# A message-passing layer: 13 of 403 edge blocks fetched row by row, the edge score made transposed, one-hots summed before the count

### What is the reference?

```python
h = relu(layernorm(x))                       # x: 12500 x 64
h0 = edge_attr @ W0 + b0                     # 412500 edges, 32 -> 64
g = gelu(gelu(h0) @ W1 + b1) @ W2 + b2
score = (h0 + g) @ W3 + b3                   # 412500 x 64
msg = h[src] * score                         # one row of 64 floats is fetched for every edge
sums = segment_sum(msg, dst, 12500)          # dst is sorted
cnt = segment_sum(ones, dst, 12500)
out = x + (sums / maximum(cnt, 1)) @ Wo + bo
```

### What does the change do?

Every 31st block, from block 29 on (29, 60, ..., 401), is a "spare" block: GpSimd gathers none of its rows. Each of its 1024 rows is fetched by a DMA of its own, 256 bytes, at an address that the issuing engine reads from the list of sources. Of a spare block's 1024 rows SyncE issues 608, spread at 20 rows for each block of the loop between its loads of edge attributes, and ScalarE issues 416, 7 behind each of its gelus. They land in two buffers of their own. The score is finished in the stacked layout (`mix`: two products of 512 columns), copied to SBUF by ScalarE with the bias (`keep_score`), and turned by four transposes (`last`). The attributes of two blocks now lie one above the other in the partitions, so that `first` is one product of 512 columns where it was two of 256. VectorE adds the 8 one-hot tiles to one (`sum_hot`), and the count is one product of 64 columns with no reduction behind it.

```diff
+PERIOD = 31
+SPARE_AT = PERIOD - 2
+SPARES = len(range(SPARE_AT, NB, PERIOD))
+SPARE_BUFS = 2
+LOADED = 32
+PARTS = BLOCK // LOADED
+Q = LOADED // TILES
+SP_PARTS = 19
+SP_ROWS = 20
+ACT_ROWS = 7
+ROW_BYTES = 4 * D
...
+        w_attr = sb("w_attr", [4 * DE, 2 * D])
+        w_in = sb("w_in", [4 * DE, P])
+        b_last = sb("b_last", [P, 1])
...
+        attr = sb("attr", [4 * DE, IN_RING // 2, HALF])
+        score_t = sb("score_t", [P, 2, HALF])
...
+        def is_spare(s):
+
+            return s % PERIOD == SPARE_AT
+
+        def place(b):
+
+            return b - (b + PERIOD - 1 - SPARE_AT) // PERIOD
+
...
+            sp.wait_ge(spare_at_ready, 1)
+            sp.wait_ge(h_out, 32 * LN_STEPS)
+
+            def spare_part(k, q):
+
+                if q == 0 and k >= SPARE_BUFS:
+                    sp.wait_ge(msg_done, (k - SPARE_BUFS) * PERIOD + SPARE_AT + 1)
+                _, at = nc.values_load_multi_w_load_instructions(
+                    spare_idx[q:q + 1, k, :], engines=(mybir.EngineType.SP,),
+                    min_val=0, max_val=(N - 1) * ROW_BYTES,
+                    skip_runtime_bounds_check_because="a source is a node, and the DMA checks its bounds")
+                for r in range(LOADED):
+                    p, t = q * Q + r // TILES, r % TILES
+                    sp.dma_start(spare_bytes[p:p + 1, k % SPARE_BUFS, t, :],
+                                 h_bytes[bass.ds(at[r], ROW_BYTES)].unsqueeze(0)).then_inc(spare_in[k], 16)
+
+            parts = [(k, q) for k in range(SPARES) for q in range(SP_PARTS)]
+            parts_done = [0]
+
+            def spare_rows(b):
+
+                while parts_done[0] < len(parts) and (parts_done[0] + 1) * LOADED <= (b + 2) * SP_ROWS:
+                    spare_part(*parts[parts_done[0]])
+                    parts_done[0] += 1
+
+            for b in range(1, NB, 2):
+                spare_rows(b)
+                if b + IN_RING - 1 < NB:
+                    sp.wait_ge(score_done, b + 1)
+                    load_attr(b + IN_RING - 1)
 
             for half in range(2):
                 k0, k1 = half * len(groups) // 2, (half + 1) * len(groups) // 2
@@ -335,11 +398,13 @@
...
             def gather(b, s, table):
-                slot = s % G_RING
+                if is_spare(s):
+                    return
+                slot = place(s) % G_RING
                 if s < IDX_FIRST and s % IDX_GROUP == 0:
                     pool.wait_ge(idx_in[s // IDX_GROUP], 16)
                 if s >= IDX_FIRST and (s - IDX_FIRST) % P == 0:
@@ -364,14 +429,16 @@
...
-                gather_ahead(b, b)
+            ringed = [b for b in range(NB) if not is_spare(b)]
+
+            def gather_ahead(n):
+
+                pool.wait_ge(msg_done, ringed[n - G_RING] + 1)
+                pool.wait_ge(score_done, ringed[n - LAG] + 1)
+                gather(ringed[n], ringed[n], h_dram)
+
+            for n in range(G_RING, len(ringed)):
+                gather_ahead(n)
 
...
+            def keep_score(b, s):
+
+                act.wait_ge(mixed, b + 1)
+                act.activation(score_t[:, s % 2, :], ps_h1[s % 2][:, :], ACT.Identity, bias=b_last[:, :]
+                               ).then_inc(kept, 1)
 
...
+            act.wait_ge(spare_at_ready, 1)
+            act.wait_ge(h_out, 32 * LN_STEPS)
+            rows_ahead = [(k, q, r) for k in range(SPARES) for q in range(SP_PARTS, PARTS) for r in range(LOADED)]
+            at = []
+
+            def spare_rows(first_row):
+
+                for k, q, r in rows_ahead[first_row:first_row + ACT_ROWS]:
+                    if r == 0:
+                        if q == SP_PARTS and k >= SPARE_BUFS:
+                            act.wait_ge(msg_done, (k - SPARE_BUFS) * PERIOD + SPARE_AT + 1)
+                        _, at[:] = nc.values_load_multi_w_load_instructions(
+                            spare_idx[q:q + 1, k, :], engines=(mybir.EngineType.Activation,),
+                            min_val=0, max_val=(N - 1) * ROW_BYTES,
+                            skip_runtime_bounds_check_because="a source is a node, and the DMA checks its bounds")
+                    p, t = q * Q + r // TILES, r % TILES
+                    act.dma_start(spare_bytes[p:p + 1, k % SPARE_BUFS, t, :],
+                                  h_bytes[bass.ds(at[r], ROW_BYTES)].unsqueeze(0)).then_inc(spare_in[k], 16)
+
             for b in range(2, NB):
+                keep_score(b - 1, b - 1)
                 gelu_second(b, b)
+                spare_rows((b - 2) * 2 * ACT_ROWS)
                 if b + 2 < NB:
                     gelu_first(b + 2, b + 2)
+                spare_rows((b - 2) * 2 * ACT_ROWS + ACT_ROWS)
+            keep_score(NB - 1, NB - 1)
...
             def first(b, s):
                 if s % 2 == 0:
-                    pe.wait_ge(attr_in[s // 2 % (IN_RING // 2)], uses(b, IN_RING) * 32)
-                for j in range(2):
-                    mm = pe.matmul(ps_h0[s % 2][:, j * 2 * P:(j + 1) * 2 * P], w_in[:, j, :],
-                                   attr[:, s % IN_RING, :, :].rearrange("p k e -> p (k e)"),
-                                   start=(j == 0), stop=(j == 1), skip_group_check=True)
-                mm.then_inc(h0_done, 1)
+                    pe.wait_ge(attr_in[s // 2 % (IN_RING // 2)], uses(b, IN_RING) * 16)
+                o = s % 2
+                pe.matmul(ps_h0[s % 2][:, :], w_in[o * 2 * DE:(o + 1) * 2 * DE, :],
+                          attr[o * 2 * DE:(o + 1) * 2 * DE, s // 2 % (IN_RING // 2), :], start=True, stop=True
+                          ).then_inc(h0_done, 1)
 
             def second(b, s):
 
                 pe.wait_ge(g1_done, b + 1)
+                if s >= 2:
+                    pe.wait_ge(kept, b - 1)
                 pe.matmul(ps_h1[s % 2][:, :], w1, g1[:, s % 2, :], start=True, stop=True
                           ).then_inc(h1_done, 1)
 
+            def mix(b, s):
+
+                pe.wait_ge(g2_done, b + 1)
+                o = s % 2
+                pe.matmul(ps_h1[s % 2][:, :], w_attr[o * 2 * DE:(o + 1) * 2 * DE, :],
+                          attr[o * 2 * DE:(o + 1) * 2 * DE, s // 2 % (IN_RING // 2), :],
+                          start=True, stop=False, skip_group_check=True)
+                pe.matmul(ps_h1[s % 2][:, :], w_gelu[:, :], g2[:, s % 2, :],
+                          start=False, stop=True, skip_group_check=True).then_inc(mixed, 1)
+
             def last(b, s):
+
                 if s >= 2:
                     pe.wait_ge(msg_done, b - 1)
-                pe.matmul(ps_s[s % 2][:, :], one_row.to_broadcast([1, P]),
-                          b_last[0:1, :, :].rearrange("p t d -> p (t d)"), start=True, stop=False,
-                          skip_group_check=True)
-                for k in range(2):
-                    four = ps_s[s % 2][:, :].rearrange("p (j k c) -> p k j c", j=2, k=2)[:, k, :, :]
-                    pe.matmul(four, attr[:, s % IN_RING, k, :],
-                              w_attr[:, :].rearrange("p (j c) -> p j c", j=2), start=False, stop=False, skip_group_check=True)
-                pe.wait_ge(g2_done, b + 1)
+                pe.wait_ge(kept, b + 1)
                 for j in range(TILES // 2):
-                    mm = pe.matmul(ps_s[s % 2][:, j * 2 * D:(j + 1) * 2 * D],
-                                   g2[:, s % 2, j * P:(j + 1) * P], w_gelu[:, :], start=False,
-                                   stop=(j == TILES // 2 - 1), skip_group_check=True)
+                    mm = pe.matmul(ps_s[s % 2][:, j * P:(j + 1) * P], score_t[:, s % 2, j * P:(j + 1) * P],
+                                   diag[:, :], start=(j == 0), stop=(j == TILES // 2 - 1),
+                                   is_transpose=True, skip_group_check=True)
                 mm.then_inc(score_done, 1)
 
             def sums(b, s, window, k):
@@ -515,12 +614,8 @@
                               msg[:, s % 2, t:t + m, :].rearrange("p t d -> p (t d)"),
                               hot[:, k, t:t + m, :].rearrange("p t n -> p (t n)"),
                               start=(t == 0), stop=(t + m >= n), skip_group_check=True)
-                for q in range(2):
-                    m = min(TILES // 2, n - q * (TILES // 2)) * WIN
-                    at = q * TILES // 2 * WIN
-                    last = pe.matmul(window[D:DC, CNT:CNT + m], ones_b[:, :],
-                                     hot_b[:, k, 2 * at + 1:2 * (at + m):2],
-                                     start=(q == 0), stop=(q == 1), skip_group_check=True)
+                last = pe.matmul(window[D:DC, CNT:CNT + WIN], ones_b[:, :], hot_sum_b[:, k, 1:2 * WIN:2],
+                                 start=True, stop=True, skip_group_check=True)
                 return last
 
...
 
                 def step(b, s):
+                    mix(b - 1, s - 1)
                     second(b, s)
                     first(b + 2, s + 2)
                     summed(b - 3, s - 3)
@@ -602,9 +699,11 @@
 
             def finish(summed):
...
```

(106 more changed lines are left out.)

29 lines of the change are left out of this document (9 added, 20 removed).

### Where does the old version spend its time?

One profiled execution on the slowest core, in us unless ns is written; L12 is line 12 of the kernel. 1 busy time (PEld: TensorE's weight loads), 2 busy tenths in 40 slices (PEclk: granted clock), 3 DMA queues, 4 the chain that ended last, 5 costly groups with the idle time before them and its releaser, 6 DMA issues.

```text
span 4043.4 us, 34896 instructions
## 1 busy us (share of the span) xinstructions
PE 3273.0 (81%) x12356; PEld 2155.4 (53%) x12357; DVE 1092.2 (27%) x2573; ACT 584.8 (14%) x838; POOL 3045.8 (75%) x3229
## 2 busy tenths in 40 slices
PE   4988888888888788888888888888888888888879
PEld 2755555555555555555555555555555555555557
DVE  7422222222222222222222222222222222222234
ACT  3211111111111111111111111111111111111111
POOL 7777777777777777777777777777777777777776
PEclk8987777777777777777777777777777777777777
DMA  6211111111111111111111111111111111111112
GB/s 160 45 42 40 39 39 39 39 39 39 39 39 41 41 39 39 40 39 40 39 39 39 39 39 39 39 39 39 40 41 39 40 39 39 39 39 39 40 37 60
DMA packets 169539, 174.68 MB, mean 43 GB/s; under 512 B 63905, under 2 KB 115618, under 8 KB 169088
## 3 DMA queue, kind: packets, MB, share of 16 engines
q0 software_dynamic: 103136, 105.82, 13.9%
q1 hardware_dynamic: 65704, 64.90, 5.5%
q10 hardware_dynamic: 616, 3.20, 0.2%
HBM read 167.28 MB, written 6.40 MB: 43 GB/s over the span
## 4 chain that ended last, share of the span: by engine, by line
POOL 73%; issue 23%; PE 3%; DVE 0%; DMA 0%; POOLq 0%; ACT 0%; DVEq 0%
POOL rows L349 73%; PE ps_h1a L556 0%; PE ps_h1b L556 0%; PE ps_sb L499 0%; PE ps_h1a L488 0%; PE ps_sb L494 0%; PE ps_wb L514 0%; PE ps_h0a L480 0%; PE ps_wa L514 0%; PE ps_h1b L488 0%; PE ps_sa L499 0%; POOLq L370 0%; PE ps_sa L494 0%; PE ps_sb L503 0%; PE ps_sa L503 0%
## 5 line engine op out<-in xcount | busy, mean ns | idle before, releaser
L349 POOL DMA_INDIRECT rows<-h_rows,idx x3175 | 2999.8, 945 | 967.6 <-issue 967.3
L514 PE MATMUL ps_wa<-ln_sq,msg 128*128 128x128 f32 x1616 | 346.5, 382 | 657.9 <-DVE msg L735 657.9
L514 PEld LDWEIGHTS ps_wa<-ln_sq,msg 128*128 128x128 f32 x1616 | 296.1, 274 | 733.0 <-issue 732.4
L735 DVE TENSOR_TENSOR msg<-ps_sa,rows 128x512 f32<-128x512 f32 x202 | 139.7, 691 | 1393.2 <-DMA rows<-h_rows,idx 1382.6
L735 DVE TENSOR_TENSOR msg<-ps_sb,rows 128x512 f32<-128x512 f32 x201 | 139.1, 692 | 1382.4 <-DMA rows<-h_rows,idx 1368.6
L413 ACT ACTIVATE g<-ps_h1a,wp 128x512 f32<-128x512 f32 x202 | 138.8, 687 | 2359.5 <-PE ps_h1a L488 2359.5
L499 PE MATMUL ps_sa<-w_attr,attr 128*128 128x256 f32 x808 | 404.0, 653 | 0.0
L499 PEld LDWEIGHTS ps_sa<-w_attr,attr 128*128 128x128 f32 x808 | 229.3, 313 | 325.7 <-issue 291.4
L494 PE MATMUL ps_sa<-b_last,wp 1*128 1x512 f32 x404 | 401.1, 1092 | 0.0
L503 PEld LDWEIGHTS ps_sa<-w_gelu,g 128*128 128x128 f32 x1616 | 376.5, 320 | 34.2
L503 PE MATMUL ps_sa<-w_gelu,g 128*128 128x128 f32 x1616 | 366.8, 404 | 0.0
(11 more groups left out here) (103 smaller groups left out, 2412.4 us busy)
## 6 DMA issues: line engine op xcount, KB each, us to landing
attr<-in_edges SPq DMA_DIRECT2D x402, 128.0 KB, 3.0
rows<-h_rows,idx POOLq DMA_INDIRECT x3175, 2.4
xs<-in_x SPq DMA_DIRECT2D x4, 700.0 KB
h_rows<-ln_d ACTq DMA_DIRECT2D x4, 700.0 KB
dst_i<-in_dst SPq DMA_DIRECT2D x1, 1612.0 KB, 26.6
rows<-in_dst_rows SPq DMA_DIRECT2D x4, 384.0 KB
out<-ln_d SPq DMA_DIRECT2D x1, 1530.0 KB
out<-ln_d SPq DMA_DIRECT2D x1, 1470.0 KB
```

The lines of the kernel that those rows point to most:

```text
L349: pool.indirect_dma_start(rows[:, slot, t, :], None, table, bass.IndirectOffsetOnAxis(ap=idx[:, s, t:t + 1], axis=0),).then_inc(gathered[s ...
L514: pe.matmul(window[0:m * D, 0:m * WIN], msg[:, s % 2, t:t + m, :].rearrange("p t d -> p (t d)"), hot[:, k, t:t + m, :].rearrange("p t n -> ...
L735: dve.tensor_tensor(msg[:, s % 2, 0:n, :], ps_s[s % 2][:, 0:n * D].rearrange("p (t d) -> p t d", d=D), rows[:, s % G_RING, 0:n, :], ALU.mu ...
```

### What were the times without the change?

| | |
|---|---|
| median time | 4045.38 us |
| the profiled execution's own time | 4045.22 us |
| span of the profiled execution | 4043.4 us |
| GpSimd (POOL) busy | 3045.8 us, 75% |
| TensorE (PE) busy | 3273.0 us, 81% |
| VectorE (DVE) busy | 1092.2 us, 27% |
| ScalarE (ACT) busy | 584.8 us, 14% |
| mean granted TensorE clock | 0.786 of full speed |

### Faster or slower?

The edit saved 2.9% of the run time.

The changed kernel takes 3925.95 us (3925.24 to 3928.06, 4 runs) where the kernel before took 4045.24 us: a ratio of 0.9706, 95% interval 0.9694 to 0.9718. That is 119 us less. The forecast was 3917 us with a range of 3903 to 3990 us; the time is inside it, 9 us above the point.

What follows compares the result with a forecast made beforehand. The prediction took GpSimd's issue of gathers to bound the loop, at 1.25 us each. Taking 104 gathers away gave 4045 - 130 + 1 to 5, about 3917 us, range 3903 to 3990 us.

Steps and rivals of the forecast that it cites:

- the loop is bound by GpSimd's issue: In the loop: GpSimd's issue of gathers sets the pace, 1.25 us a gather, 9.98 us a block of 8.
- the rest of the change lies off the path: Other engines in the loop: no cost while each stays under the new mean period of 9.66 us a block.
- The term of the sum that was too large: GpSimd's gathers: 13 blocks, 104 gathers, taken away at 1.25 us each, 130 us off the path.
- 0.30 to 0.34 us a row: SyncE's queue: time a small DMA occupied it, making 20 rows about 6.6 us, plus one attribute load.
- 6.7 was said: ScalarE, per block: three passes of 0.69 us and 14 rows, 2.1 + 4.6 = 6.7 us.
- the period of 9.66 us: The loop's new mean time a block, 390/403 x 9.98 us, which every other engine must stay under.
- the 0.45 and 0.54 us a row: Row fetches: SyncE fits up to some 0.45 us a row, ScalarE up to 0.54 us.
- a block of TensorE at 6.8 us before and 6.2 after: TensorE in the loop: work a block at full clock, about 6.8 us before and 6.2 us after.
- the items that it lists: TensorE, per block: products 4.1 us, transposes and sums at most 1.05 us each; before, also a bias row of 1.12 us.
- under 1 us was said: VectorE, per block: it gains one reduction of under 1 us.
- The 1 to 5 us allowed for start and end: Start and tail: perhaps 5 us worse from longer preparation and the extra hop through ScalarE; added as 1 to 5 us.
- The strongest way to the other side: Row fetches cost over 0.5 us; SyncE and ScalarE pace at 11 to 12 us a block, about 4500 us; slower 0.10.

### Why was the prediction right, and where it was 9 us off?

**The main cause.** GpSimd's issue of gathers sets the pace of the loop, one every 1.25 us, and the change took 104 of 3175 away. Of these, the 96 that lie ahead of block 392 are the gain: 119 us measured. Row-fetched blocks alone (13 blocks whose rows SyncE and ScalarE fetch one by one), with nothing else of the change, brought the kernel from 4047.0 to 3929.1 us; the new score and one-hots alone left it at 4048.6 against 4047.0 us. The prediction said that the loop is bound by GpSimd's issue and that the rest of the change lies off the path. Both held, and no gather of the changed kernel waited longer than the usual 0.3 us once the first index load was in.

**The step that was off.** The term of the sum that was too large is the number of gathers. The prediction counted all 104 gathers, 104 x 1.25 = 130 us. Only 96 of them, of the twelve blocks ahead of block 392, moved the end: 96 x 1.25 = 120 us. Around the message of block 392 TensorE does the projection: 48 us of products, 38 of them behind that message. Then it does ten blocks, the first in 11.0 us and the others in 5.8 us or less, while GpSimd is already ahead. The message of block 392 came 118.1 us earlier (the 2 us to 120 are 0.6 ns more for each of 3000 gathers), and the stretch from it to the end was 112.1 us where it had been 111.1. Together that is 4045.2 - 118.1 + 1.0 = 3928.1 us, which is what the profiled execution took; the median of four was 2 us lower. The thirteenth block, 401, lies in the stretch behind block 392. With it given back to GpSimd the kernel took 3928.9 us (ratio 0.9708 for 0.9706), and with all thirteen moved ahead of block 392 it took 3920.1 us, 8.8 us less on the same chip. With the projection cut to one product a group, the thirteenth block was worth 9.9 us again.

The rows to see this by were in the profile before. The chain has 3% of TensorE, and its last 110 us are nearly all projection and blocks of TensorE, with the gathers of that time beside it and not in it:

```profile
3933.97 3.34 PE ps_h1a L556 x14
...
3973.59 2.08 PE ps_h1a L488 x2
...
4033.57 1.12 PE ps_wa L514 x8
```

In a kernel as it stands, a count times a mean is the gain only over the stretch where that engine's rows are in the chain. The changed kernel shows the limit of that reading: there a second path was nearly as long, and from 60 to 366 us the chain ran through it, while the gathers went on every 1.25 us all the same.

**SyncE and ScalarE.** The prediction took 0.30 to 0.34 us a row from two small loads, 6.6 us for SyncE's 20 rows. That left the reading of the addresses out. In a tight stretch, from one attribute load at 114.35 us to the next at 127.21, 32 rows with their addresses and one load took 12.86 us, 0.40 us a row, so 20 rows are 8.0 us. For ScalarE 7 rows took 2.19 us and the reading of 32 addresses 2.30 us, an estimate of 0.38 us a row and 7.5 us a block with its three passes, where 6.7 was said. Both still fitted under the period of 9.66 us, and under the 0.45 and 0.54 us a row that the prediction gave as the limits. SyncE's limit is near all the same. With 15 row-fetched blocks (SyncE issuing 22.2 rows a block) SyncE's queue made up 37% of the chain and the gain was 26.4 us of 30, though GpSimd still waited for nothing. The same with the old score, whose attribute loads take SyncE 1.25 us a pair of blocks where the new layout's take 0.36, took 4004.9 us, with SyncE 71% of the chain. With 32 rows of each such block moved to ScalarE that came back to the ratio of the new score, 0.9637.

**TensorE, VectorE and the start.** TensorE's busy time went from 3273.0 to 3063.5 us, and no gather waited for it longer than 0.3 us up to block 392. The prediction put a block of TensorE at 6.8 us before and 6.2 after (the items that it lists add up to 7.3 before). Near the end, at a granted clock of 0.92 and 0.94, one block took 5.93 us before (4003.13 to 4009.06) and 5.82 after. A block of GpSimd is 8 x 1.2496 = 10.00 us and not 9.98. VectorE's new reduction takes 1.03 us a block, where under 1 us was said, and cost no time that can be told. At the start the first row-fetched block came 31.4 us late, and GpSimd's lead took it up whole. The 1 to 5 us allowed for start and end were in fact 1.0 us, behind block 392.

**The strongest way to the other side.** It was that a row costs over 0.5 us and SyncE sets the pace. It did not come, with 0.40 us a row. But it is the way in which a denser version did become slow: with 15 such blocks and the old score's loads SyncE set the pace, the messages came late, and GpSimd waited 106.5 us for them, in 42 waits.

The Trainium skill's page "DMA: Bandwidth & Descriptors", section "Issuing engine by pattern", gives GpSimd for indirect loads. For the cost of a row the traces here agree with that choice: SyncE spends 0.40 us on one row, and GpSimd 1.25 us on 128. They also show its limit: GpSimd was the one engine on the path, and SyncE and ScalarE had the time to spare, so that 13,312 plain DMAs at addresses read from the index list gained 119 us.

### What carries over to other kernels?

When an engine sets the pace by the number of its instructions, work moved to idle engines pays by that count even at forty times the cost, until their own queues come near the period. Ask first up to which point of the program that engine is in the chain, and take the work away ahead of it: here the same thirteenth block was worth nothing at block 401 and about 9 us at block 388. And count what an engine's queue does besides. With 15 row-fetched blocks, SyncE's other loads took 0.36, 0.84 or 1.25 us of its queue a pair of blocks, and the kernels took 3898.9, 3913.5 and 4004.9 us; the last one also has the old score, but with 32 rows of each such block taken off SyncE it took 3904.9 us.

### What did the runs show of the hardware that was not expected?

The queue time of a DMA on SyncE depends on its shape and not only on its bytes. The same 256 KB of attributes took 0.36 us as one DMA of 128 rows of 2 KB, 0.84 us as two of 128 rows of 1 KB, and 1.25 us as the two of the old layout (64 partitions with two pieces of 1 KB each). The bytes are the same in all three. Why the times differ was not tried.

13,312 further small DMAs on two queues hardly slowed the gathers: 1.2502 us each for 1.2496, and 1.2504 with the new score and none of them.
